# First image in halves, loads reordered, spiking-weight conversions moved, six extra warm-up matmuls

**Profiler page.** How to read it: one execution, slowest core, us unless ns; L and a number is a source line. 1 busy time by engine, 2 the same in 40 slices (tenths; PEclk the granted TensorE clock), 3 DMA queues, 4 the chain that set the end, 5 groups by cost and what they waited for, 6 DMA issues and landing times.

```text
span 577.4 us, 12304 instructions; the slowest of 8 cores (571.1 to 577.4 us)
## 1 busy us (share of the span) xinstructions
PE 558.7 (97%) x3838; PEld 546.5 (95%) x3838; DVE 521.2 (90%) x1703; ACT 367.8 (64%) x927; POOL 313.6 (54%) x492
## 2 busy tenths in 40 slices
PE   6889999999999999999999999999999999999995
PEld 6779999999999999999999999999999999999895
DVE  5648899999999999999999999999999999979776
ACT  2456775777767576776757667775757777675641
POOL 1327746675555567655556766555566655555620
PEclk8779999999999999999999999999999999999998
DMA  8933334423234343313434331333434132121000
GB/s 219 211 86 111 110 110 111 124 64 83 90 110 124 111 124 87 98 51 111 124 110 124 108 105 36 103 118 109 124 110 125 58 80 98 55 69 62 9 8 20
DMA packets 15740, 56.18 MB, mean 97 GB/s; under 512 B 2743, under 2 KB 8252, under 8 KB 12604
## 3 DMA queue, kind: packets, MB, share of 16 engines
q1 hardware_dynamic: 15676, 55.40, 33.9%
HBM read 52.25 MB, written 3.15 MB: 96 GB/s over the span
## 4 chain that ended last, share of the span: by engine, by line
PE 86%; DVE 4%; SPq 3%; DMA 2%; issue 2%; POOL 1%; ACT 1%; POOLq 0%; DVEq 0%
PE f_ps L374 15%; PE f_ps L375 14%; PE f_ps L334 13%; PE f_ps L336 13%; PE lif_ps L420 9%; PE lif_ps L436 7%; PE t_ps L360 4%; PE t_ps L361 4%; SPq L305 2%; DMA xT<-x_cols 2%; PE misc_ps L385 2%; PE f_ps L420 2%; POOL mixed L954 1%; DVE bn L631 1%; PE misc_ps L394 1%
## 5 line engine op out<-in xcount | busy, mean ns | idle before, releaser
L954 POOL TENSOR_TENSOR mixed<-gelu,mixed 128x192 f32<-128x192 f32 x256 | 138.2, 572 | 27.1 <-DVE mixed L774 27.0
L334 PE MATMUL f_ps<-fc_w,xT 96*128 96x196 f32 x512 | 130.5, 336 | 3.9 <-ACT xT L511 2.2
L374 PE MATMUL f_ps<-fc_main,hT_main 128*128 128x192 f32 x512 | 130.0, 335 | 0.6 <-ACT hT_tail L522 0.3
L336 PE MATMUL f_ps<-fc_w,xT 97*128 97x196 f32 x512 | 129.2, 333 | 0.0
L375 PE MATMUL f_ps<-fc_tail,hT_tail 68*128 68x192 f32 x512 | 125.9, 327 | 0.0
L938 POOL TENSOR_TENSOR rstd<-var,minus_half 128x2 f32<-128x2 f32 x32 | 22.4, 701 | 187.4 <-DVE var L705 187.4
L334 PEld LDWEIGHTS f_ps<-fc_w,xT 96*128 96x128 f32 x512 | 90.9, 193 | 5.5 <-ACT gelu L506 2.8
L336 PEld LDWEIGHTS f_ps<-fc_w,xT 97*128 97x128 f32 x512 | 93.1, 193 | 0.0
L375 PEld LDWEIGHTS f_ps<-fc_tail,hT_tail 68*128 68x128 f32 x512 | 91.0, 191 | 0.0
L631 DVE BATCH_NORM_STATS2 bn<-xT 96x6 f32<-96x512 f32 x128 | 79.9, 676 | 11.0 <-DMA xT<-x_cols 11.0
L374 PEld LDWEIGHTS f_ps<-fc_main,hT_main 128*128 128x128 f32 x512 | 84.3, 191 | 4.1 <-issue 3.3
(11 more groups left out here) (103 smaller groups left out, 1131.6 us busy)
## 6 DMA issues: line engine op xcount, KB each, us to landing
xT<-x_cols SPq DMA_DIRECT2D x32, 768.0 KB, 7.4
xs<-x_rows SPq DMA_DIRECT2D x32, 768.0 KB, 4.8
out<-result SPq DMA_DIRECT2D x32, 96.0 KB, 4.3
w_raw<-w_t SPq DMA_DIRECT2D x1, 576.0 KB
u<-w_t SPq DMA_DIRECT2D x1, 384.0 KB
u<-w_t SPq DMA_DIRECT2D x2, 192.0 KB
fc_w<-fc_cat SPq DMA_DIRECT2D x2, 73.5 KB
fc_main<-fc_rows SPq DMA_DIRECT2D x1, 96.0 KB
```

Of the source, the lines that this page charges most:

```text
L334: nc.tensor.matmul(f1_out[p % 2][:, a, :], cols[0:CUT, 0, tile], fc1_w[0:CUT, 0, :], start=True, stop=False)
L336: last = nc.tensor.matmul(f1_out[p % 2][:, a, :], cols[:, 1, tile], fc1_w[:, 1, :], start=False, stop=True)
L374: nc.tensor.matmul(f2_out[p % 2][:, a, :], hT_main[:, tile], fc2_main[:], start=True, stop=False)
L954: last = nc.gpsimd.tensor_tensor(mixed[i % 2][:, j, 0:C].rearrange("p (e u) -> p e u", e=E), gelu[i % 2][:, j, :].rearrange("p (e u) -> p ...
```

**Old kernel.**

- median of 3 runs: 577.54 us (577.17 to 578.09)
- the profiled execution, its own time: 579.19 us
- its span, slowest core (core 5); all cores: 577.4 us; 571.1 to 577.4 us
- mean granted clock, all cores: 0.981 to 0.987
- TensorE (PE) busy: 558.7 us (97%)
- VectorE (DVE) busy: 521.2 us (90%)
- ScalarE (ACT) busy: 367.8 us (64%)
- GpSimd (POOL) busy: 313.6 us (54%)
- one normalization of a half of an image (L511, ACT): 1244 ns mean
- fc1 matmuls L334 and L336, 512 of each: 336 and 333 ns mean

**Task.**

```python
x = x + moe(_gn(x), ...)          # every position; _gn is a group norm per image, 32 groups
x = x + lif_mlp(_gn(x), W1, b1, W2, b2)

def moe(x):                        # 4 experts of 48 hidden channels, the top 2 weigh in
    probs = softmax(x @ router_w.T + router_b)
    combine = top-2 of probs, renormalised
    hmid = gelu(einsum('bsc,ehc->bseh', x, fc1_w) + fc1_b)
    return einsum('bseh,ech->bsc', hmid * combine, fc2_w) + einsum('bse,ec->bsc', combine, fc2_b)

def lif_mlp(x):                    # the leading axis is time
    h = x @ W1.T + b1              # 192 -> 768
    y = lif(h) @ W2.T + b2         # 768 -> 192
    return lif(y)                  # v += (x - v) / 2; spike where v >= 1, then v = 0
```

**Modification.** Image 0 arrives in two transfers, each with its own semaphore, and its statistics and normalization follow the halves. The first load group loses the identity and the mask, which go with the fc2 weights behind images 1 and 2. The loads of image 3 and of the second image's rows go ahead of the spiking weights. The ones rows of the image buffers are set by GpSimd instead of VectorE. The conversions of the spiking weights on ScalarE stood at the ends of iterations 0, 1 and 2, one part each; now the first (W1) stands at the end of iteration 1 and two at the end of iteration 2, and the two remainders on GpSimd move from iterations 1 and 2 to 2 and 3. ScalarE normalizes image 1 one slot earlier in iteration 0. TensorE gets six warm-up matmuls behind the last pair of fc1 of image 0.

```diff
--- before.py
+++ after.py
@@ -216,10 +216,14 @@
         gn1_out = f2_ps[1][0:CUT, 2 * C:2 * C + 4]
 
         first_in = sem("first_in")
+        fc2_in = sem("fc2_in")
+        first_cols = sem("first_cols")
+        first_xhat = sem("first_xhat")
         second_in = sem("second_in")
         cols_loaded = [sem(f"cols_loaded{r}") for r in range(COL_RING)]
         rows_loaded = [sem(f"rows_loaded{r}") for r in range(ROW_RING)]
         ones_set = sem("ones_set")
+        rows_set = sem("rows_set")
         constants_set = sem("constants_set")
         halved = sem("halved")
         weights_hi = sem("weights_hi")
@@ -263,7 +267,7 @@
 
         dve_landed = sem("dve_landed")
 
-        FIRST_LOADS, SECOND_LOADS, WARM_UP = 7, 9, 12
+        FIRST_LOADS, FC2_LOADS, SECOND_LOADS, WARM_UP = 5, 5, 6, 12
 
         block = ctx.enter_context(nc.Block())
 
@@ -283,30 +287,35 @@
                     sp.wait_ge(x1_ready, PAIRS * (i - ROW_RING) + PAIRS)
                 sp.dma_start(xs[r][:], x_rows[i]).then_inc(rows_loaded[r], 16)
 
-            load_cols(0)
+            sp.dma_start(xT[0][0:CUT, 0, :], x_cols[0][:, 0, :]).then_inc(first_cols, 16)
+            sp.dma_start(xT[0][0:CUT, 1, :], x_cols[0][:, 1, :]).then_inc(cols_loaded[0], 16)
             for dst, src in (
                 (gmean[:], group_mean),
                 (fc1_w[0:CUT, 0, :], fc1_cat[0:CUT]), (fc1_w[0:CUT, 1, :], fc1_cat[CUT:C]),
                 (fc1_w[CUT:CUT + 1, 1, 0:C], fc1_b),
                 (fc1_w[CUT:CUT + 1, 1, C:CE], router_b.rearrange("(a e) -> a e", a=1)),
-                (ident[:], identity), (gmask[:], group_mask),
             ):
                 sp.dma_start(dst, src).then_inc(first_in, 16)
             load_cols(1)
             load_cols(2)
+            for dst, src in (
+                (ident[:], identity), (gmask[:], group_mask),
+                (fc2_main[:], fc2_rows[0:P]), (fc2_tail[0:TAIL], fc2_rows[P:C]), (fc2_tail[TAIL:TAIL + E], fc2_b),
+            ):
+                sp.dma_start(dst, src).then_inc(fc2_in, 16)
             load_rows(0)
+            load_cols(3)
+            load_rows(1)
             for dst, src in (
-                (fc2_main[:], fc2_rows[0:P]), (fc2_tail[0:TAIL], fc2_rows[P:C]), (fc2_tail[TAIL:TAIL + E], fc2_b),
                 (w1_raw, w1_t[0:P]), (w1_tail_raw[0:TAIL], w1_t[P:C]), (w1_tail_raw[TAIL:P], w1_t[P:C]),
                 (w2_raw, w2_t.rearrange("(m p) c -> p m c", p=P)),
                 (half_b1[:], b1.rearrange("(m p) -> p m", p=P)),
                 (half_b2[:], b2.rearrange("(a c) -> a c", a=1).to_broadcast([P, C])),
             ):
                 sp.dma_start(dst, src, allow_slow_non_contiguous=True).then_inc(second_in, 16)
-            load_rows(1)
 
             for i in range(ITERATIONS):
-                if i + 3 < T:
+                if 4 <= i + 3 < T:
                     load_cols(i + 3)
                 if 2 <= i + 1 < T:
                     load_rows(i + 1)
@@ -323,7 +332,9 @@
         @block.tensor
         def _(pe):
             def fc1(i, p):
-                if p == 0:
+                if i == 0 and p == 0:
+                    pe.wait_ge(first_xhat, 1)
+                elif p == 0 or (i, p) == (0, 2):
                     pe.wait_ge(xhat_ready, i + 1)
 
                 if PAIRS * i + p >= 2:
@@ -399,7 +410,7 @@
                 first, count = groups[q]
                 blocks = blocks_per_unit(count, HALF_M)
                 if unit == 0:
-                    pe.wait_ge(weights_lo, 2)
+                    pe.wait_ge(weights_lo, 1)
                     pe.wait_ge(lo_ready, q + 1)
 
                 if q >= FIRST_LAST:
@@ -426,6 +437,8 @@
 
                 if n == 0 and q < FIRST_LAST:
                     pe.wait_ge(u1_ready, units_before[q + 1])
+                if q == 0 and n == 0:
+                    pe.wait_ge(weights_lo, 2)
                 if lif2_before[q] + n >= 1:
                     pe.wait_ge(y_read, lif2_before[q] + n)
                 for m in range(M):
@@ -438,9 +451,9 @@
                 last.then_inc(lif2_done, 1)
 
 
-            def warm_up(count):
+            def warm_up(count, bank=t_ps[1]):
                 for _ in range(count):
-                    nc.tensor.matmul(t_ps[1][:, 0:P], ones[:], ones[:], start=True, stop=True)
+                    nc.tensor.matmul(bank[:, 0:P], ones[:], ones[:], start=True, stop=True)
 
             pe.wait_ge(ones_set, 1)
             warm_up(WARM_UP)
@@ -456,7 +469,7 @@
                     if 0 <= t < T:
                         if slot == 4:
                             if t == 0:
-                                pe.wait_ge(second_in, 16 * SECOND_LOADS)
+                                pe.wait_ge(fc2_in, 16 * FC2_LOADS)
                             transposes(t, 0)
                             transposes(t, 1)
                         elif slot in (5, 6):
@@ -471,11 +484,13 @@
                     if (i, slot) == (-2, 6):
                         warm_up(WARM_UP)
 
-                        pe.wait_ge(ones_set, 2)
+                        pe.wait_ge(rows_set, 1)
                     for q, n in plan["lif2"].get((i, slot), []):
                         lif2(q, n)
                     for q, unit in plan["lif1"].get((i, slot), []):
                         lif1(q, unit)
+                    if (i, slot) == (0, 3):
+                        warm_up(WARM_UP // 2, lif_ps)
                     if (i, slot) in ((T, 8), (T + 1, 2)):
                         warm_up(WARM_UP)
 
@@ -486,11 +501,11 @@
                 if part == 0:
                     act.wait_ge(second_in, 16 * SECOND_LOADS)
                     nc.scalar.activation(half_b1[:], half_b1[:], ACT.Identity, scale=0.5)
+                    nc.scalar.activation(w1_hi[:], w1_raw, ACT.Identity)
+                    nc.scalar.activation(w1_tail_hi[:], w1_tail_raw, ACT.Identity).then_inc(weights_hi, 1)
+                elif part == 1:
                     nc.scalar.activation(half_b2[:], half_b2[:], ACT.Identity, scale=0.5)
                     nc.scalar.activation(w2_raw, w2_raw, ACT.Identity, scale=0.5).then_inc(halved, 1)
-                elif part == 1:
-                    nc.scalar.activation(w1_hi[:], w1_raw, ACT.Identity)
-                    nc.scalar.activation(w1_tail_hi[:], w1_tail_raw, ACT.Identity).then_inc(weights_hi, 1)
                 else:
                     act.wait_ge(halved, 1)
                     nc.scalar.activation(w2_hi, w2_raw, ACT.Identity).then_inc(weights_hi, 1)
@@ -512,6 +527,15 @@
                                             scale=rstd1[:, g:g + 1])
                 if g == 1:
                     last.then_inc(xhat_ready, 1)
+
+            def normalize_first():
+                act.wait_ge(rstd1_ready, 1)
+                for h in range(2):
+                    for g in range(2):
+                        place = xT[0][0:CUT, g, S // 2 * h:S // 2 * h + S // 2]
+                        last = nc.scalar.activation(place, place, ACT.Identity, bias=shift1[:, g:g + 1],
+                                                    scale=rstd1[:, g:g + 1])
+                    last.then_inc(first_xhat if h == 0 else xhat_ready, 1)
 
             def out_of_psum(t, p):
                 act.wait_ge(hT_written, PAIRS * t + p + 1)
@@ -590,8 +614,10 @@
                     if 4 <= slot <= 6 and 0 <= t < T:
                         out_of_psum(t, slot - 3)
 
-                    earlier = 2 if i == 0 else 0
-                    if slot in (4 - earlier, 5 - earlier) and 0 <= i + 1 < T:
+                    earlier = 3 if i == 0 else 0
+                    if (i, slot) == (-1, 4):
+                        normalize_first()
+                    if slot in (4 - earlier, 5 - earlier) and 1 <= i + 1 < T:
                         normalize(i + 1, slot + earlier - 4)
                     if 0 <= t < T:
                         if slot == 7:
@@ -603,8 +629,11 @@
                         normalize_own(i - 2)
                     for q in plan["high"].get((i, slot), []):
                         high(q)
-                    if slot == 8 and 0 <= i < 3:
-                        weights_high(i)
+                    if (i, slot) == (1, 8):
+                        weights_high(0)
+                    if (i, slot) == (2, 8):
+                        weights_high(1)
+                        weights_high(2)
                     for q, unit in plan["lif1"].get((i, slot), []):
                         potential_inputs(q, unit)
 
@@ -624,7 +653,10 @@
                     dve.wait_ge(dve_landed, landed[name])
 
             def channel_stats(i, g):
-                dve.wait_ge(cols_loaded[i % COL_RING], 16 * (i // COL_RING + 1))
+                if (i, g) == (0, 0):
+                    dve.wait_ge(first_cols, 16)
+                else:
+                    dve.wait_ge(cols_loaded[i % COL_RING], 16 * (i // COL_RING + 1))
                 cols = xT[i % COL_RING]
                 for h in range(2):
                     half = slice(S // 2 * h, S // 2 * h + S // 2)
```

(11 more changed lines are left out.)

**Effect.** The kernel needs nearly the same time, 0.46% less.

| | before | after |
|---|---|---|
| median of 6 runs | 577.02 us (576.2 to 578.09) | 574.37 us (572.8 to 575.55) |
| the profiled execution, its own time | 579.19 us | 573.29 us |
| its span, slowest core; all cores | 577.4 us; 571.1 to 577.4 | 571.4 us; 568.4 to 571.4 |
| mean granted clock, all cores | 0.981 to 0.987 | 0.988 to 0.991 |

The ratio is 0.9954 with a 95% interval of 0.9934 to 0.9973: 2.65 us faster. Executions in which all cores of one die ran at a lower clock are left out of every number from here on.

What follows compares the result with a forecast made beforehand. The prediction took TensorE, busy 97% of the span, to bound the kernel. 4.6 us won at image 0's transposes less 1.2 us given back at the conversions made 3.4 us: 574.0 us, range 571.4 to 576.6.

Steps and rivals of the forecast that it cites:

- TensorE bounds the kernel, and that an early gain lasts: Whole kernel: TensorE is busy 97% of the span; what it starts earlier in the first 50 us, the rest follows equally.
- halving the first image brings 0.4 us at most: Start: fc1 of image 0 comes about 2 us earlier, but TensorE then stands at image 1's statistics; 0.4 us at most.
- the earlier normalization delays the last gelu by 0.7 us: Image 0: image 1's earlier normalization stands ahead of the last gelu and delays it by about 0.7 us.
- the mixing sets the start of image 0's transposes, near 29.4 us instead of 34.02: Image 0: mixing ends at 28.87 us, so the transposes start near 29.4 instead of 34.02; 4.6 us won.
- TensorE then idles 2 us and its clock may fall, balanced against the removed statistics wait: After image 1's fc1, about 27.5 us: some 2 us idle may lower the clock; image 3's removed statistics wait offsets it.
- the conversions give back 1.2 us: Ends of iterations 1 and 2: ScalarE's conversions grow by about 0.2 and 1.5 us, costing TensorE 1.2 us more.
- The prediction's way to the other side: Clock halves from 27.5 us through iteration 1's transposes and fc2, again at iteration 2's conversions; returns about 4 us, leaving 578.0.

**Why the prediction was right, and which terms were off.**

The prediction said 574.0 us, 3.4 us ahead of the 577.54 us measured first; the result was 574.37 us, 2.65 us ahead of 577.02 us. Direction and place were right. Several terms were mis-sized, one step was wrong, and the loss that the sum took from one core was a different one on each core, so that the sum came out near the result is in part luck. Leads at an image are told below by the start of TensorE's transpose of that image's first residual, median over the eight cores of a profiled execution.

**The main cause.** At the start of the kernel before, three things held TensorE at nearly the same time, and the change takes all three away: a stretch at half clock, the wait for image 3, and a start that was 1.6 us later. In the profile of before TensorE ran at half clock for 3.5 to 13.5 us on every core between 20 and 45 us, 7 us on the median core, and after the change for none. Seven microseconds at half clock are 3.5 us of full-speed work (an estimate), and with the last gelu of image 0 ending 1.6 us earlier (20.1 against 21.7 us) that makes 5.1 of the 5.2 us by which image 0 is ahead. The wait for image 3 lay right beside it: TensorE stood 0.9 to 2.9 us for that image's statistics on three cores, and on the other five the statistics were ready at most 1.1 us before it came for them. So keeping the clock up would alone have given little, as far as these rows tell; no run did that and nothing else. ScalarE's wait for the last weight, 0.15 to 4.39 us, cost TensorE 0.3 to 2.0 us of waiting on four cores and none on the others.

**What the runs show of it.** The two moves, image 3's load ahead of the spiking weights and the conversions out of the first image's iteration, are worth nothing apart. With only the loads of image 3 and the second rows put back behind the weights the kernel took 582.05 us, and with only the conversions put back 582.86 us, both slower than the 578.3 to 578.5 us of the kernel before on the same chips; the whole change is at 0.9954 of the time before. In the first case TensorE stood 0.2 to 6.7 us at image 3's statistics, in the second 6.8 to 11.6 us behind a gelu, longer than before, since the weights land later when image 3 goes ahead of them. With these two moves kept, but the first image whole, the ones rows set by VectorE, the old normalization slot and no extra matmuls, the kernel had 3.3 of the 5.2 us at image 0, had lost them again by image 2, and took 577.04 us (ratio 0.9969, its interval overlapping that of the whole change).

What the rest gives can be told in part from the traces. The earlier normalization and the six matmuls fill the same gap: TensorE's wait for image 1's normalization, 2.00 us with neither and 0.67 us or less with either one. Behind the 2.00 us the clock fell within 2 us on seven of eight cores before the change and on two of eight with the two moves alone; where the gap was 0.67 us or less it did not fall there on any core of five kernels. So each undone alone changed nothing (573.7 and 576.0 us without the matmuls, 575.11 us with the old slot), which does not show that the pair is worth nothing: the two cores whose clock fell behind the 2.00 us were 1 to 3 us later at image 0 than the other six. No run undid both with the first image still in halves, and why the clock fell on seven cores in one kernel and on two in the other, behind equal waits, stays open. The halved first image is the other part: VectorE's first statistics started 1.5 us earlier with it (5.15 against 6.69 us with the two moves alone). VectorE had set the ones rows by 5.4 us, and whole images came 0.6 to 2.1 us later than that, so the ones rows held nothing by themselves; with the halves, which came from 4.6 us on, they would have held up to 0.8 us on four cores.

**That TensorE bounds the kernel, and that an early gain lasts:** right. The changed kernel was 5.2 us ahead at image 0, 3.4 us at image 3 and still 3.3 us at image 31, the last.

**That halving the first image brings 0.4 us at most:** too little. The statistics of image 1 did start only 0.9 us earlier (median 11.5 against 12.4 us; 10.7 to 13.5 us on the cores before, 10.4 to 12.6 us after), and the prediction had taken 13.52 us, the latest of the eight cores, for typical. But fc1 of image 0 started and its last gelu ended some 1.6 us earlier.

**That the earlier normalization delays the last gelu by 0.7 us:** too much. That gelu ended at 20.1 us (median), and at 20.0 us with the normalization back in its old slot.

**That the mixing sets the start of image 0's transposes, near 29.4 us instead of 34.02:** the right wait, with 28.26 us on the slowest core. The prediction's own terms, 28.87 - 0.4 + 0.7, add up to 29.2. What held the 34.02 us is not in the sum: the prediction names the half clock as a loss and gives it no price, but TensorE was itself at work there, at half clock from 22.9 to 33.1 us on that core. The one core before the change whose clock stayed up in that stretch had its transposes at 28.8 us, without any of the change. Over the cores they started at 28.8 to 34.8 us before and at 26.7 to 28.7 us after, 4.1 us between the medians against 4.6 forecast; read from the slowest core of each execution the gain was 5.8 us. The slowest core is the one to read for what bounds the time, but its losses at the start are partly that execution's luck with the transfers and the clock.

**That TensorE then idles 2 us and its clock may fall, balanced against the removed statistics wait:** this step failed. ScalarE waited 2.47 us for VectorE's mixing weights before the first gelu of image 1, so TensorE's idle time was split, 1.04 us inside fc1 and 0.35 us ahead of the transposes, and the clock stayed at 1.00. The removed wait was left unopposed and gave 1.1 us more: from the transposes of image 0 to the first matmul of image 2 it took 9.2 us before and 8.1 us after between the medians of the cores, and on the slowest core 11.4 us before (34.02 to 45.42).

**That the conversions give back 1.2 us:** the mechanism was right, the size too small. The waits for a gelu grew by 1.45 us in iteration 2 (0.36 to 1.81) and by 0.1 us in iteration 1 (0.77 to 0.87), and on three of eight cores the clock was down to a mean of 0.83 over 52 to 62 us. The lead shrank from 5.4 us at image 1 to 3.4 us at image 3. The prediction's way to the other side had the clock fall twice, in iteration 1 and here; it fell here alone, and not on every core. Moving one of the three conversions an iteration later removed the fall on all eight cores and gave 572.23 us, with all four runs within 0.8 us, where those of the changed kernel spread over 2.8 us. The time is that of the slowest of eight cores, and it takes one core with a fallen clock to set it.

Taken together, 4.6 - 1.2 = 3.4 us was forecast; the marks give 4.1 + 1.1 - 2.0 = 3.2 us. The gain left out at the removed wait and the loss under-sized at the conversions nearly cancel.

**What to carry to other kernels.**

When work at the start is moved off one wait, look for the next engine that waits on the same loads: here two waits ran side by side, and a change that took away only one of them was slower than none. A busy engine can hide a loss: at half clock TensorE's rows show work and hardly a wait, so read the granted clock of every core before a late start is put down to another engine. Two parts of a change that fill the same gap have to be undone together, or neither seems to matter. Work that is put off must not be put down in one lump on an engine with a place in the pipeline; compare the lump with the slack of the buffer ring behind it (here two banks, and 2.7 us of conversions gave TensorE 1.8 us of idle time). In a program on several cores, read a start-up loss on all of them before its size goes into a sum.

**What the runs showed of the hardware.**

The same idle time of TensorE, 1.81 us on each core somewhere in 52 to 59 us, was followed by a fall to half clock on three of eight cores in the changed kernel and on six of eight with only the loads and conversions moved (two or three of eight in three other variants that keep this wait); a wait of 0.60 us at the same place was followed by none. A wait of 2.00 us ahead of image 1's fc1 was followed by such a fall on seven of eight cores before the change, and on two of eight with only the loads and conversions moved; these two were the ones whose clock did not fall at 52 to 60 us. The Trainium skill ("TensorE: Matmul & The Clock Gate", Part 1, on the warm-up) says that the clock's monitor runs free of the program, so that one kernel meets it in different phases from run to run. These traces agree as far as one execution of each kernel goes: 3 of 8 and 6 of 8 behind 1.81 us, 7 of 8 and 2 of 8 behind 2.00 us.

SyncE's issue of two small transfers, the biases of the spiking layer (3 KB and 96 KB), held the queue for 9.91 us before and 10.86 us after on the slowest core (6.3 to 9.9 us and 10.3 to 12.7 us over the eight), and every load behind them in the program began only then. The timeline of before, core 5, with the four weight transfers, 1,344 KB in all, ahead of them:

```profile
7.72 1.68 SPq L305 DMA_DIRECT2D u<-w_t  x3
...
9.44 0.59 SPq L305 DMA_DIRECT2D w_raw<-w_t  x1
...
10.07 9.91 SPq L305 DMA_DIRECT2D half_b<-b  x2
```

The Trainium skill ("DMA: Bandwidth & Descriptors", Rules for kernel authors) says that a transfer whose last dimension is strided becomes one descriptor for each element; the first bias is such a transfer, 768 elements of 4 bytes. No run here took it alone, and the queues were full at the time (a DMA share of 0.99 to 1.03 from 10 to 20 us), so how much of the 10 us is the descriptors' stays open.
